# Attention over sorted edges: weighing and sums moved to a step's head, and a wait for each quad of gathers

## What was changed

Three parts. On POOL a wait is added after each quad of gathers, until all four have landed. On VectorE `weigh` moves to the head of the step (except j = 1), and both additions stand together, ahead of the products (for j = 2 behind them, where the unit's rescaling is done). On PE `out` moves to the head of the step for j > 1, ahead of `expand` for j = 0, and stays last for j = 1. On ScalarE `sums`, which writes the exponentials beside the weighed values, moves to the head of the step except for j = 1.

```diff
                                     for u in range(QU * j, QU * j + QU):
                                         pool.indirect_dma_start(out=KV[:, s, u, :], ...).then_inc(kv_in[k], 16)
+                                    hold(pool, kv_in[k], 16 * QU * (b + 1))
...
                         def step(b, k, new=True):
                             j, past = k % HP, began(b, k - HP) and (new or k < HP)
-                            summing = began(b, k - LAG - 1)
+                            summing, weighing = began(b, k - LAG - 1), began(b, k - LAG) and (new or k < LAG)
                             if summing:
                                 t = tiles_of(b, k)
+
+                            def sums():
+                                for x in range(2):
+                                    add(b, k, x, t[x])
+                            if weighing and j != 1:
+                                weigh(b, k)
+                            if summing and j != 2:
+                                sums()
                             if new:
                                 products(b, k)
                             if past and j == 0:
                                 unit_ends(b, k)
                             if past and j == 1:
                                 maxima(b, k)
-                            if summing:
-                                add(b, k, 0, t[0])
+                            if summing and j == 2:
+                                sums()
                             if new:
                                 scores(b, k)
                             if past and j == 0:
                                 across(b, k)
-                            if summing:
-                                add(b, k, 1, t[1])
-                            if began(b, k - LAG) and (new or k < LAG):
+                            if weighing and j == 1:
                                 weigh(b, k)
...
                             g, o = 2 * b + k // HP, 1 - k // HP
+                            if began(b, k - LAG) and j > 1:
+                                out(b, k)
                             if past and j == 0:
                                 hold(pe, scored, RING * b + k)
...
                                 nc.tensor.transpose(psM[:, 0:P], S[:, o, :, :].rearrange("p i h -> p (i h)"), ident[:, :]).then_inc(rows_s, 1)
+                            if began(b, k - LAG) and j == 0:
+                                out(b, k)
                             if new:
                                 expand(b, k)
...
-                            if began(b, k - LAG):
+                            if began(b, k - LAG) and j == 1:
                                 out(b, k)
...
                         def step(b, k, new=True):
                             j, past = k % HP, began(b, k - HP) and (new or k < HP)
+                            if began(b, k - LAG) and j != 1:
+                                sums(b, k)
                             if new:
                                 one_hots(b, k)
...
-                            if began(b, k - LAG):
+                            if began(b, k - LAG) and j == 1:
                                 sums(b, k)
```

## The program it belongs to

```python
def _L1_gnn_ref(h, src, dst, W_qkv, b_qkv, W_out, b_out):
    ...
    q, k, v = (qkv[:, 0], qkv[:, 1], qkv[:, 2])
    score = jnp.einsum('ehd,ehd->eh', q[dst], k[src]) * SCALE
    mx = jax.ops.segment_max(score, dst, num_segments=n)
    ex = jnp.exp(score - mx[dst])
    denom = jax.ops.segment_sum(ex, dst, num_segments=n)
    attn = ex / denom[dst]
    msg = attn[:, :, None] * v[src]
    h_new = jax.ops.segment_sum(msg, dst, num_segments=n)
    ...
```

## Where the time went without the edit

| | us |
|---|---|
| median of three runs | 3854.81 |
| lowest, highest | 3854.33, 3857.00 |
| the profiled execution's own time | 3852.79 |
| its span in the trace | 3851.0 |
| first and last gather of K and V (start) | 2249.3, 3170.0 |

### One profiled run, no edit

How to read it: one execution, slowest core, us unless ns; L and a number is a source line. 1 busy time by engine, 2 the same in 40 slices (tenths; PEclk the granted TensorE clock), 3 DMA queues, 4 the chain that set the end, 5 groups by cost and what they waited for, 6 DMA issues and landing times. The chain is left out here.

```text
span 3851.0 us, 49530 instructions
## 1 busy us (share of the span) xinstructions
PE 2309.2 (60%) x10556; PEld 1753.6 (46%) x10557; DVE 1649.8 (43%) x3861; ACT 864.9 (22%) x2090; POOL 1817.6 (47%) x1584
## 2 busy tenths in 40 slices
PE   2877777773521111399963676666666665506983
PEld 1655555552321110377742345555455553406981
DVE  4222222222386663200036556666666665323436
ACT  0222222221200001022220133333333331101320
POOL 0688888885007775377731044444444440042004
PEclk7777676775755555599975788888988887558995
DMA  6776676767101110142224154444444441341223
GB/s 230 124 101 99 102 101 100 102 94 151 47 37 45 44 53 6 39 150 55 51 65 139 70 168 124 124 122 129 121 133 122 121 122 38 110 155 61 69 88 113
DMA packets 261770, 377.97 MB, mean 98 GB/s; under 512 B 43691, under 2 KB 203587, under 8 KB 257859
## 3 DMA queue, kind: packets, MB, share of 16 engines
q0 software_dynamic: 118560, 188.95, 25.0%
q1 hardware_dynamic: 128883, 148.58, 12.4%
q10 hardware_dynamic: 14256, 39.58, 2.7%
HBM read 245.26 MB, written 131.72 MB: 98 GB/s over the span
## 5 line engine op out<-in xcount | busy, mean ns | idle before, releaser
L1151 POOL DMA_INDIRECT sum_tab<-Vs,spot x416 | 683.6, 1643 | 226.3 <-issue 115.5
L2191 POOL DMA_INDIRECT KV<-kv_tab,iS x448 | 430.2, 960 | 359.0 <-DVE msg L2291 225.6
L1086 PE MATMUL psV<-XN,Bs 128*128 x832 | 346.0, 539 | 191.7 <-issue 159.5
L909 POOL DMA_INDIRECT by_dst_tab<-payS,posS x256 | 289.3, 1130 | 298.9 <-DVE payS L848 218.4
L2367 PE MATMUL psO<-msg,hot 128*128 128x264 f32 x896 | 318.5, 517 | 186.4 <-DVE msg L2291 115.7
L2367 PEld LDWEIGHTS psO<-msg,hot 128*128 128x128 f32 x896 | 217.8, 254 | 250.8 <-issue 194.2
L1086 PEld LDWEIGHTS psV<-XN,Bs 128*128 128x128 f32 x832 | 173.2, 250 | 335.2 <-issue 327.7
L1521 POOL DMA_INDIRECT hs<-h_tab,iS x256 | 242.9, 949 | 88.6 <-issue 76.9
L1127 ACT COPY Vs<-psV 128x512 f32<-128x512 f32 x208 | 121.9, 586 | 617.3 <-DMA sum_tab<-Vs,spot 578.0
L2420 ACT ACTIVATE away<-iota_free,dlN 128x128 f32<-128x128 f32 x456 | 145.7, 390 | 479.9 <-PE psO L2367 447.3
L2356 PE MATMUL psQ<-Qs,hotT 128*128 x904 | 226.4, 395 | 11.9 <-ACT hotT L2429 7.2
(11 more groups left out here) (486 smaller groups left out, 4317.2 us busy)
## 6 DMA issues: line engine op xcount, KB each, us to landing
kb<-key_rows SPq DMA_DIRECT2D x104, 256.0 KB
kb<-key_tab SPq DMA_DIRECT2D x16, 1024.0 KB
sum_tab<-zeros ACTq DMA_DIRECT2D x8, 1664.0 KB, 17.7
parts<-sum_tab SPq DMA_DIRECT2D x20, 640.0 KB
ye_tab<-Ye SPq DMA_DIRECT2D x20, 640.0 KB
Y<-ye_tab SPq DMA_DIRECT2D x20, 640.0 KB
disp_tab<-blank ACTq DMA_DIRECT2D x5, 1792.0 KB
xb<-disp_tab SPq DMA_DIRECT2D x68, 128.0 KB
```

The lines of the kernel that those rows point to most:

```text
L909: pool.indirect_dma_start(out=table, out_offset=bass.IndirectOffsetOnAxis(ap=posS[:, s, u:u + 1], axis=0), in_=payS[:, s, u, :].bitcast(I3 ...
L1086: ins = nc.tensor.matmul(psV[:, r % 4, x, :], Bs[:, q % 2, 2 * h + x, :], XN[:, bass.ds(t, 1), :].rearrange("p a d -> p (a d)"), start=Tru ...
L1151: pool.indirect_dma_start(out=sum_tabs[k], out_offset=bass.IndirectOffsetOnAxis(ap=spot[:, s, u:u + 1], axis=0), in_=Vs[:, j % VR, :], in_ ...
L2191: pool.indirect_dma_start(out=KV[:, s, u, :], out_offset=None, in_=kv_tab, in_offset=bass.IndirectOffsetOnAxis(ap=iS[:, s, u:u + 1], axis= ...
```

## On the chip

The kernel now needs 0.91% more time.

The changed kernel takes 3889.83 us (median of 7 runs, 3885.56 to 3892.70) against 3853.82 us of the kernel before measured beside it (8 runs). The ratio is 1.0091, 95% interval 1.0080 to 1.0103: slower by 0.9%, or 36 us. (A ratio and its interval are taken over repeated executions, and can differ by 0.1% from the quotient of the two medians.) The prediction, 3846 us in a range of 3806 to 3882, missed in direction and in range.

A forecast was written before the change was run, and what follows sets the result against it. It took POOL's serial round of gathers, landing and restart as the stage's bound, 922 us against 925 before. With -3 us there and -6 us in the tail, -9 us in sum, it forecast 3846 us, range 3806 to 3882.

The forecast's parts named there:

- the ring of a step: Attention stage: ACT, PE and VectorE wait on each other in turn, pacing a step at 6.62 us; reordering removes ACT's 2.6 us wait.
- the reordering alone is worth some 80 us in the stage: Attention stage without the POOL bound: 30 to 31 us a unit, 7.6 us a quad, giving back some 80 us.
- the joins that stay: Maxima and exponentials in a unit, counted with VectorE's 21.5 us busy time to estimate 30 to 31 us a unit.
- POOL becomes the bound: Gathers on POOL, with the added wait, run serially at 8.2 us a quad; 922 us against 925 before.
- the copy of its indices: On POOL, once a unit: copying the unit's gather indices adds 0.45 us, counted 27 times.
- the 3.76 us of the prediction: From the start of a quad's last gather until the quad is seen landed: 3.76 us, about 0.1 us of it counted twice.
- the tail behind the last product: Stage's end after the last product, 36 us: it loses its ring too, about 6 us less.
- The other side: Second semaphore wait costs POOL another 0.1 us, landing stays long: 8.45 us a quad, 3874 us; chance of slower 0.33.

## Afterwards

### Why the change made the kernel slower, and why the prediction missed

**The main cause.** The attention stage is slower because POOL, after every quad (four gathers of K and V rows), waits until they have landed before it issues the next four. Nothing overlaps the landing of a quad's last gather on POOL any more, for 112 quads in a row, and this serial round on POOL becomes the slowest in the stage. With that one wait taken out the changed kernel took 3818.17 us, 1.0% faster than the kernel before (3858.54 us beside it), instead of 0.9% slower; the time from VectorE's first multiplication of the stage (its products, one for each quad) to its last fell from 966.7 to 895.6 us. With the wait alone, on the kernel before, the time was 3900.22 us against 3858.54, and first to last products took 967.4 us, as long as with the whole change. With the same waits, each for the landing of the previous quad, the time was 3820.70 us, so the open landing costs and not the instruction. With a wait after each pair of gathers it was 4212.04 us.

**That the reordering breaks the ring of a step** was right: in the kernel before, ScalarE built one-hots only after PE's output products, and these waited for a column that ScalarE wrote last. ScalarE's wait for the output products fell from 441.4 to 136.9 us. Without the wait on POOL the shortest interval between products is 5.58 us on average, against 5.93 before.

**That the reordering alone is worth some 80 us in the stage, at 30 to 31 us a unit (four quads),** was too much. With the reordering and no wait on POOL, first to last products took 895.6 us instead of 925.1, 29.5 us less, and a steady unit 32.9 us instead of 34.1; with a tail 8.1 us shorter the kernel gained 40 us (3858.54 to 3818.17 us on one chip). The estimate added the joins that stay to VectorE's busy time, 21.5 us of the unit, which leaves 8.5 to 9.5 us idle. VectorE's idle time was 12.6 us a unit before and 10.9 us with the reordering alone. Its wait for transposed scores, 3.2 us a unit, went, but a wait of 2.9 us for the row ends came, where 0.3 us had been, because PE now has the output products and the expansion ahead of them; 0.8 us a unit more now lies between the two additions that stand together. That these moved waits are what the forecast missed is read from the trace and from the order of the code; no run took one of them away alone. PE's mean granted clock fell as well, from 0.90 to 0.80 in the stage's middle, and the matmuls of the expansion took 433 ns on average there instead of 387 (those of the output products 480 instead of 515); what part the clock has in the smaller gain is not shown. This miss did not set the outcome, as POOL's round is longer than either unit.

**That POOL becomes the bound, and hides the reordering's gain,** was right, and it was the size of this term that failed. The prediction had 8.2 us for a quad and 0.45 us more a unit for the copy of its indices, 33.25 us a unit and 922 us for the stage, just under the 925 us of before; with a shorter tail that made 9 us gained. One unit in the middle of the trace after took 35.06 us on POOL, the units of the steady part 34.9 us on average, and the stage 966.7 us from first to last products. So a stage that would have been a wash came out 41.6 us longer. Two parts of the sum were too small, by about as much each:

- Between first and last gather of a quad the prediction had 3.75 us, 15.00 for the four quads of a unit; it was 15.64 in that unit. Some gathers take 1.1 to 1.9 us instead of 0.95, and all of these run into VectorE's weighing (below). Over the stage POOL's busy time for gathers is 443.7 us against 430.2 before, and from first to last gather's start the 112 quads took 442.8 us, where 3.75 us each make 420. This term the prediction held fixed.
- From a last gather's start to the next quad the prediction had 4.45 us, and 0.45 once a unit, 18.25; it was 19.42 in that unit. Over the stage these 111 gaps came to 526.4 us, where the prediction's terms make 506.1.

What was too small in the second part is not the landing itself, but what follows it. By the semaphore's increments in the trace after, a quad had landed 3.56 to 4.39 us after its last gather's start in the loop's first pass (median 3.75) and 3.68 us after it in the later passes (median), so the 3.76 us of the prediction were near enough. POOL's restart was not. The prediction had taken 0.78 us from a wait for a weighing, and took 0.1 us off, as part of the 3.76 was held to be VectorE's own wake. At the start of the stage, where the 3.76 was read, that wake is 0.02 us: there was nothing to take off. And after a landing POOL passes two waits, for the landing and for the weighing that frees the place, and the second ends 0.16 us after the first; the gather starts 0.73 us after the last wait, as it did before. Together POOL's next gather starts 0.93 us after the landing, not 0.68, and 3.68 + 0.93 = 4.61 us is the gap of the later passes within a unit (4.62 on average).

The first pass shows neither. This is the second quad after the change:

```profile
2264.45 0.94 POOL L2191 DMA_INDIRECT KV<-kv_tab,iS  x1 [0.30 <-issue]
...
2268.16 1.22 DVE L2221 TENSOR_TENSOR KV<-KV,psQ 128x1024 f32<-128x1024 f32 x1 [5.16 <-DMA KV<-kv_tab,iS]
2268.40 0.94 POOL L2191 DMA_INDIRECT KV<-kv_tab,iS  x1 [3.00 <-DMA KV<-kv_tab,iS]
```

There the last gather's start to the next quad is 3.95 us, with the products 0.02 us and POOL 0.26 us behind the landing; in the loop's later passes it is mostly 4.3 to 4.9 us, with the products 0.32 us and POOL 0.93 us behind. In the first pass the waits compare with constants and there is no wait for weighing; later they compare with register values, each with an increment of a tick behind it. Of the 0.67 us more on POOL, the second wait is 0.16; that the rest comes from the register values is argued from the code and was not run alone.

The gap counted from the gather's start hardly depends on how many gathers are in flight: the median from issue to landing, for the gathers of which the trace's view tells it, is 3.5 us with a wait after each pair, 3.6 us with a wait after each quad and 3.7 us without a wait. The Trainium skill, page "DMA: Bandwidth & Descriptors", section "Anatomy of one DMA — SWDGE (gpsimd) path", puts a DMA issued by GpSimd at about 2.0 us fixed and bytes / 436e3 us more, and says that the fixed part is dominated by completion latency. For 128 rows of 2 KiB that would be an estimate of 2.6 us. The 3.6 us are counted from the start of a gather instruction of 0.95 us; from its end they are 2.7 us, which agrees with the estimate. For a wait on the issuing engine the 3.6 us decide.

**That the tail behind the last products loses its ring** was right: from there to the division it takes 29.5 us instead of 39.9, 10.4 us less, where 6 us of gain were forecast.

**The other side had been named:** 8.45 us a quad and 3874 us, if the second wait costs POOL 0.1 us more and the landing is long. The second wait was there, at 0.16 us, but the stretched gathers were not in it. With the copy's share of 0.11 us a quad that side had 8.56 us, and the measured average is 8.71. The range, up to 3882 us, was drawn from the landing and this wait alone, while the term is multiplied by 112 and each 0.1 us of it is 11 us.

### What to carry to other kernels

Before a wait for a landing is put on the engine that issues the transfers, add up its serial round: issues, landing, and restart, with each read in the steady part of the loop and not in its first pass (here a restart of 0.93 us against 0.26), and the issues as they are beside the other engine's work. If the round comes within a few per cent of the pace of the stage, wait for the group of transfers before the last one instead, where the data allow it; here that kept the wait, and the gain to within 2.5 us. When work moves ahead on an in-order engine, look for what it now stands in front of: the wait for scores went and one for row ends, nearly as long, came.

### What the runs showed of the hardware

A gather on POOL takes 0.95 us, but 1.1 to 1.9 us when it starts while VectorE's weighing runs, which reads two operands in SBUF. After the change that was so for 36 gathers, and every one of them ended 0.82 or 0.83 us after the weighing ended. For one, a weighing ran from 2703.16 to 2704.39 us, and the gather that began at 2703.81 ended at 2705.21, 1.40 us later. In the kernel before there were only 7 such gathers, since POOL was released by a weighing's end and its gathers ran between two weighings. The excess over the usual length adds up to 19.4 us after, against 6.0 us before.

The Trainium skill, page "SBUF — State Buffer", section "Who interferes with whom", says that a VectorE instruction with two SBUF inputs contends with a GpSimd instruction that reads SBUF, as the gather does with its indices, and that the port pair they share is an exclusive lock. The constant 0.82 us from the weighing's end to the gather's end agrees with that; no gather of over 1.1 us was found beside the products alone, whose second operand lies in PSUM. The other way round nothing shows: the weighings that began 0.26 to 0.78 us into one of 26 gathers took at most 1.23 us, as the others did. The port itself was not tested by a run.

PE's mean granted clock, over stretches at both of its levels (2.4 and 1.2 GHz), was 0.90 of full speed in the middle of the stage before (2400 to 3150 us) and 0.80 after. It is no cause of the slowdown: the reordering without the wait has 0.80 too (2400 to 3100 us) and is the faster kernel, and the wait without the reordering has 0.88 and is slower than either.
